# Padding edge records that name 128 different source nodes, in a two-layer graph network on one core

## The edit

The 128 padding records had src, weight and type 0. Now record p of them has src p (one iota over the partitions), and weight and type 0 as before. The wait counts go up by one for the added instruction, here and at the two other places that wait for the constants.

```diff
-            pool.memset(pad_rec[:, 1:4], 0.0).then_inc(const_iota, 1)
-            pool.wait_ge(const_iota, 9)
+            pool.iota(pad_rec[:, 1:2], pattern=[[1, 1]], base=0, channel_multiplier=1,
+                      allow_small_or_imprecise_dtypes=True).then_inc(const_iota, 1)
+            pool.memset(pad_rec[:, 2:4], 0.0).then_inc(const_iota, 1)
+            pool.wait_ge(const_iota, 10)
             pool.dma_start(rec_dram[E:E + P, :], pad_rec[:, :]).then_inc(pad_stored, 16)
...
-            act.wait_ge(const_iota, 9)
+            act.wait_ge(const_iota, 10)
...
-                    dve.wait_ge(const_iota, 9)
+                    dve.wait_ge(const_iota, 10)
```

## The program it belongs to

```python
# layer 0: both directions of each edge, one half of the features each
x_fwd = segment_sum(w * x[dst, :128], src) / clip(deg_src, 1)
x_bwd = segment_sum(w * x[src, 128:], dst) / clip(deg_dst, 1)
x = layernorm(x + concatenate([x_fwd, x_bwd], axis=-1))
# layer 1
m = clifford_linear(x[src] * rel[type], msg_w, msg_b) * sigmoid(rel[type] @ gate_w.T + gate_b)
m = m * (deg_src[src] * deg_dst[dst]) ** -0.5
h = clifford_linear(x + segment_sum(m, dst), upd_w, upd_b)
x = layernorm(x + h)
```

## The kernel as it stood

| what | before |
|---|---|
| median of 3 | 3809.89 us (3806.81 to 3817.24) |
| profiled execution | 3825.57 us, span 3823.7 us |
| busy: TensorE / VectorE / ScalarE / GpSimd | 2956.4 / 2713.5 / 1454.6 / 2602.4 us |
| gathers of layer 0, L578 | 880, mean 955 ns, from about 1280 to 2406 us |
| gathers of layer 1, L597 | 880, mean 987 ns, up to about 3710 us |
| moved by DMA | 506.40 MB, mean 132 GB/s |

### Its profile

One profiled execution on the slowest core, in us unless ns is written; L12 is line 12 of the kernel. 1 busy time (PEld: TensorE's weight loads), 2 busy tenths in 40 slices (PEclk: granted clock), 3 DMA queues, 4 the chain that ended last, 5 costly groups with the idle time before them and its releaser, 6 DMA issues.

```text
span 3823.7 us, 97787 instructions
## 1 busy us (share of the span) xinstructions
PE 2956.4 (77%) x23072; PEld 2512.3 (66%) x23073; DVE 2713.5 (71%) x8909; ACT 1454.6 (38%) x5396; POOL 2602.4 (68%) x2662
## 2 busy tenths in 40 slices
PE   1799999999999677778778777667666676667665
PEld 0688888888888566666666666455555555555544
DVE  7666666666666566666666666688888878788868
ACT  5465555655565344444444444321111111111113
POOL 2577777777777777777777777037777777777750
PEclk9899999999999899999999999899999999999988
DMA  4233333333332455555555556346666656566672
GB/s 117 71 106 103 106 103 103 105 103 106 103 105 104 121 142 144 141 143 143 140 143 144 139 143 130 56 122 175 174 174 180 173 170 179 169 175 174 174 129 67
DMA packets 375745, 506.40 MB, mean 132 GB/s; under 512 B 186608, under 2 KB 234296, under 8 KB 375596
## 3 DMA queue, kind: packets, MB, share of 16 engines
q0 software_dynamic: 98736, 234.36, 24.5%
q1 hardware_dynamic: 213625, 184.56, 17.1%
q10 hardware_dynamic: 63360, 87.21, 6.3%
HBM read 345.52 MB, written 160.33 MB: 132 GB/s over the span
## 4 chain that ended last, share of the span: by engine, by line
issue 27%; POOL 19%; SPq 17%; DVE 17%; DMA 10%; DVEq 4%; PE 4%; POOLq 0%; ACT 0%; ACTq 0%
POOL ring L578 16%; SPq L437 9%; SPq L387 6%; DMA records<-edge_records 5%; DVE acc L1336 5%; DVE ring L1311 3%; DVE onehot_w L1304 3%; DMA ring<-scaled_nodes,gather_idx 3%; POOL rows_by_source L563 2%; DVEq L387 2%; DVE product L1327 1%; PE bank L1687 1%; PE bank L1641 1%; DMA rows_by_source<-ring,scatter_idx 1%; DVE product L1322 1%
## 5 line engine op out<-in xcount | busy, mean ns | idle before, releaser
L597 POOL DMA_INDIRECT ring<-scaled_nodes,gather_idx x880 | 868.9, 987 | 435.2 <-issue 422.4
L563 POOL DMA_INDIRECT rows_by_source<-ring,scatter_idx x880 | 871.7, 991 | 306.2 <-issue 224.8
L1496 PE MATMUL bank<-rel_parts,acc 125*128 125x258 bf16 x7920 | 962.4, 274 | 106.3 <-DVE acc L1072 103.0
L578 POOL DMA_INDIRECT ring<-in_x_dram,gather_idx x880 | 840.4, 955 | 297.7 <-issue 284.5
L1496 PEld LDWEIGHTS bank<-rel_parts,acc 125*128 125x128 bf16 x7920 | 756.8, 98 | 252.9 <-DVE acc L1072 144.2
L1687 PE MATMUL bank<-product,onehot_w 128*128 128x257 f32 x1760 | 499.9, 408 | 368.8 <-DVE product L1322 361.6
L1687 PEld LDWEIGHTS bank<-product,onehot_w 128*128 128x128 f32 x1760 | 313.3, 198 | 464.1 <-issue 432.4
L1336 DVE TENSOR_TENSOR acc<-acc,bank 128x257 f32 x880 | 372.5, 423 | 114.7 <-PE bank L1687 37.1
L1174 DVE TENSOR_TENSOR acc<-acc,bank 128x129 f32 x880 | 255.5, 290 | 277.2 <-PE bank L1557 188.9
L835 ACT CAST gather_idx<-records 128x4 int32 (+1 forms) x220 | 43.3, 197 | 1018.5 <-DMA ring<-scaled_nodes,gather_idx 1018.5
L1072 DVE TENSOR_SCALAR acc<-types_early,iota_type 125x256 bf16<-125x256 bf16 (+1 forms) x1760 | 369.0, 283 | 26.9 <-ACT types_early L641 19.0
(11 more groups left out here) (223 smaller groups left out, 4223.6 us busy)
## 6 DMA issues: line engine op xcount, KB each, us to landing
ring<-early_relation_rows SPq DMA_DIRECT2D x220, 387.0 KB, 3.9
ring<-rows_by_source SPq DMA_DIRECT2D x220, 325.0 KB
early_relation_rows<-product ACTq DMA_DIRECT2D x220, 258.0 KB
early_relation_rows<-product ACTq DMA_DIRECT2D x220, 129.0 KB
records<-edge_records SPq DMA_DIRECT2D x880, 2.0 KB
rows_by_source<-ring,scatter_idx POOLq DMA_INDIRECT x880
ring<-in_x_dram,gather_idx POOLq DMA_INDIRECT x880
ring<-scaled_nodes,gather_idx POOLq DMA_INDIRECT x880
```

Of the source, the lines that this page charges most:

```text
L563: pool.indirect_dma_start(row_dram, bass.IndirectOffsetOnAxis(ap=scatter_idx[m][:, s:s + 1], axis=0), out_rows[m][:, s * W0:(s + 1) * W0], ...
L578: pool.indirect_dma_start(xg[q][:, s * H:(s + 1) * H], None, x_halves, bass.IndirectOffsetOnAxis(ap=gather_idx[q][:, s:s + 1], axis=0)).th ...
L597: pool.indirect_dma_start(hg[q][:, s * W1:(s + 1) * W1], None, h_dram, bass.IndirectOffsetOnAxis(ap=gather_idx[q][:, s:s + 1], axis=0)).th ...
L1496: mm = pe.matmul(banks[t][:, 0:W1], early_onehot[q][:, c0:c0 + P], rel_part[part][:, k * W1:(k + 1) * W1], start=(part == 0 and k == 0), s ...
```

## Timing with the edit

Change in run time: -0.81%.

| | before | after |
|---|---|---|
| median of 5 | 3816.41 us (3806.81 to 3818.52) | 3785.62 us (3778.34 to 3787.1) |
| ratio, 95% interval | | 0.9919 (0.9908 to 0.9930) |
| profiled execution | 3825.57 us | 3786.27 us, span 3784.4 us |

Faster by 30.8 us, or 0.81%, inside the range given. The median of before is now that of five executions, 6.5 us above the three known at first. The two profiled executions differ by 39.3 us; 9 us of that is the profiled execution of before lying above its own median, so the traces are read here for where the time went and the timed runs for how much.

A forecast was written before the change was run, and what follows sets the result against it. GpSimd's issue of gathers paces both stages until slow padding groups at their ends; removing waits and late landings gives 11.4 + 4 + 10.4 + 4.3 = 30 us, so 3809.9 - 30 = 3780 us, range 3770 to 3793 us.

The forecast's parts named there:

- The main cause: Padding tiles of both gathering stages: 128 descriptors read node 0's row and queue up; 128 neighbouring rows give about 30 us.
- last 32 gathers, backward: Backward stage's last groups: GpSimd waited five times, 12.9 us, for indices held up by late gathers; about 11.4 us back.
- last gather of the backward stage to the first of layer 1: Behind the backward stage's last issue: late landing of its last gather, estimated like layer 1's, 4 us less.
- last 32 gathers, layer 1: Layer 1's last groups: GpSimd waited five times, 11.9 us, for products of late rows; about 10.4 us back.
- last gather to the end of the kernel: Behind layer 1's last issue: last gather took 8.45 us to land against an ordinary 4.16 us; 4.3 us less.
- the clock does not pace the slow stretches: Slow last groups of both stages: TensorE clock, 0.83 there, is not what paces them; no gain assigned.
- The strongest way to miss: Padding gathers stay slow through crowded neighbouring rows or another cause than the shared row: 3810 us; within 0.3%, chance 0.07.

## Afterwards

### Why the prediction was right

**The main cause.** The tiles that hold only padding made every gather fetch one row 128 times, and reads of one row get in each other's way; spread over different rows they do so little or not at all. With all padding on one other row (node 3000) the kernel took 3816.9 us beside 3819.3 us before, no gain that can be told from noise; with as few as two rows it took 3791.4 us, ratio 0.9929, against 0.9919 (0.9908 to 0.9930) for the 128 rows of the change. With one row in all 880 tiles it took 4779.8 us: a group of four gathers, 512 reads, took 7.58 us in the backward stage and 7.27 us in layer 1, where it ordinarily takes 5.10 and 5.29 us at the pace of GpSimd's issue.

**What the padding paid.** Worked out from the edge list, 854 tiles hold real edges and 26 only padding: six and a half groups at the end of each gathering stage. At 2.0 to 2.5 us more a group that is 13 to 16 us in each stage, less what the two buffers ahead swallow, plus the slow landing of the last group. The trace shows it as 12.9 us of waits in the backward stage and 11.9 us in layer 1 before.

**The sum, term by term.** The prediction added four terms: the waits of GpSimd among the last groups of either stage, and the late landing of the last gather behind either. One pair of traces is thin for terms of a few us, so the table sets the traces with a stage's padding on one row (the kernel before, all padding on node 3000, and for layer 1 also the kernel with layer 1 alone put back) beside the traces with different rows (the kernel after, nodes 0 and 1 by turns, nodes 0 and 3000 by turns, and for the backward stage also the kernel with layer 1 alone put back). The last 32 gathers are counted from issue to issue; all figures are us, and the last column is the difference of the means.

| stretch | predicted gain | on one row | on different rows | less |
|---|---|---|---|---|
| last 32 gathers, backward | 11.4 | 50.6, 52.0 | 38.9, 39.1, 38.9, 39.0 | 12.3 |
| last gather of the backward stage to the first of layer 1 | 4 | 128.5, 128.0 | 122.3, 122.1, 123.6, 121.1 | 6.0 |
| last 32 gathers, layer 1 | 10.4 | 49.6, 48.1, 48.9 | 39.6, 42.2, 39.6 | 8.4 |
| last gather to the end of the kernel | 4.3 | 114.5, 115.6, 117.3 | 112.1, 110.6, 110.7 | 4.6 |

Together that is 31.3 us, and 30.8 us was timed. The mechanism of each term was right. The term that was clearly mis-sized is the end of the backward stage, put at 4 us and worth 6.0; layer 1's waits gave somewhat less than predicted, in part because two adjoining rows (the 42.2) still hinder each other there. That the sum of 30 us came so near is partly luck, as these misses cancel. The time of 3780 us missed the 3785.6 us measured mostly because the median of before turned out 6.5 us higher than the one it started from. Putting layer 1 alone back to one row cost 13 us, give or take 8 (0.9953 against 0.9919), which agrees with the 8.4 + 4.6 us.

**The end of the backward stage, 4 predicted, 6.0 measured.** The prediction had no row for this landing and took layer 1's as an estimate. ScalarE's scaling of the last gathered group, before and after the change (start us, us, engine, line, operation, idle before it), shows it:

```profile
2414.01 1.28 ACT L738 ACTIVATE ring<-ring,weight 128x128 f32<-128x128 f32 x4 [1.84 <-issue]
```

```profile
2390.59 1.28 ACT L740 ACTIVATE ring<-ring,weight 128x128 f32<-128x128 f32 x4 [1.27 <-issue]
```

The last gather was issued at 2405.11 us before and at 2387.74 us after, so the scaling began 8.9 us behind it and now 2.85 us: 6.0 us less. A second path was slow as well, and the chain that ended last before the change runs along it: the plain load of `rows_by_source`, which another engine issues, and TensorE's work behind it.

```profile
2397.24 8.52 DMA ring<-rows_by_source
...
2409.28 2.06 PE bank L1557 x8
```

After the change the last such load was issued at 2386.24 us and its rows were in use at 2390.50 us, 4.3 us later; VectorE waited 5.7 us for these loads in all before, and no such wait is listed after. The Trainium skill says in "DMA: Bandwidth & Descriptors", section "Issuing engines are not separate DMA queues", that DMAs from whichever engine share the same 16 DMA engines and interleave; this trace agrees, with 0.96 of them busy between 2380 and 2400 us before, and slow gathers held up a load that read other rows.

**The end of layer 1, 4.3 predicted, 4.6 measured.** Here the two traces of before and after alone mislead: between them the end shrank by 2.4 us only (114.5 to 112.1). The product of the last gathered group began 8.47 us behind the last issue before (3709.24 to 3717.71) and 3.58 us after (3672.27 to 3675.85), 4.9 us less. But the first matmuls of the final stage ran slower after, as these rows of before and of after show:

```profile
3724.82 1.03 PE L1730 MATMUL bank<-both_t,onehot_w 128*128 128x256 f32 x4
...
3720.00:3740.00 20.00, 18.40 (x95) 14.50 (x93) 14.61 (x41) 10.99 (x33) 0.00 (x0) 0.94 0.00 1
```

```profile
3683.09 1.91 PE L1732 MATMUL bank<-both_t,onehot_w 128*128 128x256 f32 x4
...
3680.00:3700.00 20.00, 18.40 (x85) 14.92 (x85) 12.76 (x37) 10.44 (x32) 0.00 (x0) 0.80 0.00 1
```

The same four matmuls took 1.91 us in place of 1.03, at a mean granted clock of 0.80 in that stretch against 0.94 in the stretch that held them before: part of it at the lower of the two levels, 1.2 GHz. From the last sum to the first statistics the kernel took 13.2 us (3680.93 to 3694.17) where it took 10.3 before (3723.12 to 3733.43). That is no price of the change. With layer 1's padding put back on one row the same matmuls were slow too, and with padding on nodes 0 and 1 by turns they were fast:

```profile
3696.58 1.92 PE L1736 MATMUL bank<-both_t,onehot_w 128*128 128x256 f32 x4
```

```profile
3690.09 1.03 PE L1734 MATMUL bank<-both_t,onehot_w 128*128 128x256 f32 x4
```

Over the three traces with layer 1's padding on one row this stretch took 10.3, 11.8 and 13.2 us, over the three with different rows 13.2, 10.3 and 11.7 us. What sets the clock there was not tried. The landing itself fell from 8.5, 7.8 and 8.1 us to 3.6, 4.85 and 3.6 us, by 4.1 us on average, close to the 4.3 us predicted. The prediction also said that the clock does not pace the slow stretches: GpSimd's waits there ended with ScalarE's indices and VectorE's products behind late rows, not with TensorE's work, but no run changed the clock alone.

**The strongest way to miss.** The prediction named crowding: 128 neighbouring rows might be as slow as one. It isn't so: the padding groups after the change run at 0.52 and 0.61 of the DMA engines, like any others. A weaker form is true: with just two adjoining rows, layer 1 needed 0.90 of the DMA engines at 166 GB/s, with two rows 3000 nodes apart 0.57 at 179 GB/s, at the same number of reads of each row. It cost little time: the last 32 gathers took 42.2 us in place of 39.6, and the last landing 4.85 us in place of 3.6. The Trainium skill reports in "DMA: Bandwidth & Descriptors", section "Latency and other measured facts", that the pitch between the rows that parallel streams touch in HBM, at pitches of 512 KiB and more, changes the rate of a copy of equal bytes, and infers, unverified, that streams meet in the same channel. These runs agree that addresses alone move the rate; they don't show what is shared.

### What to carry to other kernels

Padding that adds nothing to the result still does its memory traffic, and one index for all of it, 0 or any other, was the slow case here: give padding lanes different rows, an iota will do. To find such a spot, look for stretches where the DMA share rises while GB/s falls (here from 0.53 at 145 GB/s to 0.96 at 104), and ask what the addresses there have in common. Count a gain from faster landings only up to what waits next, here GpSimd's issue. And do not size a term of a few us from one pair of traces: a stretch that the change does not touch took 10.3 to 13.2 us here on either side of it.

### What the hardware showed that was not expected

- Reading one row over and over took about as long for a short row as for a long one: with one row everywhere, a group of 512 reads took 7.58 us at 512 bytes each (14.8 ns a read) in the backward stage and 7.27 us at 1032 bytes each (14.2 ns) in layer 1. This speaks against bytes as what such reads queue for; but the two stages differ in their other traffic too, and no run varied the size alone.
- Two rows are enough to hide nearly all of it at this pace, 5.1 to 5.3 us for 512 reads; in layer 1 two adjoining rows of 1032 bytes still kept the DMA engines at 0.90, two distant ones at 0.57, while in the backward stage two half rows, 512 bytes each and a whole row's pitch of 1 KB apart, showed an ordinary 0.51. Where the reads meet, in the memory or on the way to it, stays open.
